# Layer norms and router steps of two batches taken in one chain, in a two-layer cross-attention and feed-forward kernel

## The diff under test

The chains of 15 steps run in nine iterations rather than fourteen: `LN_IN` and `LN_OUT` list which batches' "in" and "out" norms each chain takes, up to six tiles in one. The working tiles get a slot for every chain, so that no chain waits for the use of an older one. The router runs in five groups rather than eight (`ROUTED`), three of them of two batches; its transposes, evacuations, products and marks take four tiles at once, and `t2` is twice as wide. In layer 1 the gathers of batches 6 and 7 are issued together at step 5 of iteration 0, and the adding of the gathered rows goes ahead of the chain that needs them.

```diff
         LN_LEN = 15
+        LN_IN = {-4: (0,), -3: (1,), -2: (2, 3), 0: (4, 5), 2: (6, 7)}
+        LN_OUT = {2: (0,), 4: (1, 2), 6: (3, 4), 8: (5, 6), 9: (7,)}
+        CHAINS = sorted(set(LN_IN) | set(LN_OUT))
+        ROUTED = {3: (0,), 5: (1, 2), 7: (3, 4), 9: (5, 6), 10: (7,)}
+        GROUPS = sorted(ROUTED)
         PER_LAYER = dict(
-            ln_step=LN_LEN * (B + 6), st_done=16 * B, exp_done=16 * B, a_done=16 * B, red_done=16 * B, pv_done=4 * B,
+            ln_step=LN_LEN * len(CHAINS), st_done=16 * B, exp_done=16 * B, a_done=16 * B, red_done=16 * B, pv_done=4 * B,
...
-        LNB = -4
+
+        def chain_tiles(b):
+            return [(t, "in", n) for n in LN_IN.get(b, ()) for t in (2 * n, 2 * n + 1)] + \
+                   [(t, "out", n) for n in LN_OUT.get(b, ()) for t in (2 * n, 2 * n + 1)]
+
+        def chain_of(table, n):
+            return next(CHAINS.index(b) for b in table if n in table[b])
+
+        def column(c, kind, t):
+            return next(i for i, (u, k, n) in enumerate(chain_tiles(CHAINS[c])) if u == t and k == kind)
...
-            return (b + 5,) if s == 1 and ok(b + 5) and b >= 1 else ()
+            return (6, 7) if (b, s) == (0, 5) else ()
...
-        def ln_cols(b):
-
-            return (0 if ok(b + 4) else 2), (4 if ok(b - 2) else 2)
+        def routed_tiles(b):
+            return slice(2 * ROUTED[b][0], 2 * ROUTED[b][-1] + 2)
 
...
-                if s == 7 and ok(b - 2):
-                    n = b - 2
-                    pool.wait_ge(*upto("ln_step", L, LN_LEN * (b - LNB + 1)))
-                    for i in range(2):
-                        t = 2 * n + i
-                        last = G.tensor_scalar(xn[:, t, :], x[:, t, :], nw[:, b % 2, 1, 2 + i:3 + i], nmr[:, b % 2, 2 + i:3 + i], ALU.mult, ALU.add)
+                for n in LN_OUT.get(b, ()) if s == 7 else ():
+                    k = chain_of(LN_OUT, n)
+                    pool.wait_ge(*upto("ln_step", L, LN_LEN * (k + 1)))
+                    for t in (2 * n, 2 * n + 1):
+                        j = column(k, "out", t)
+                        last = G.tensor_scalar(xn[:, t, :], x[:, t, :], nw[:, k, 1, j:j + 1], nmr[:, k, j:j + 1], ALU.mult, ALU.add)
                     last.then_inc(sm("xn2_ready"), 1)
                     pool.wait_ge(*upto("xn2_ready", L, n + 1))
-                if L == 0 and s == (1 if b < B else 7) and ok(b - 4):
-                    n = b - 4
-                    t = slice(2 * n, 2 * n + 2)
-                    pool.wait_ge(sm("pos_red"), n + 1)
+                if L == 0 and s == (1 if b < B else 7) and b - 1 in ROUTED:
+                    g = GROUPS.index(b - 1)
+                    first, last_n = ROUTED[b - 1][0], ROUTED[b - 1][-1]
+                    t = slice(2 * first, 2 * last_n + 2)
+                    pool.wait_ge(sm("pos_red"), g + 1)
                     pl(G.tensor_scalar(ebase[:, t], m1[:, t], -float(REG), float(E8 * REG), ALU.mult, ALU.add))
                     pl(G.tensor_tensor(ebase[:, t], posf[:, t], ebase[:, t], ALU.add))
                     pl(G.tensor_copy(slot[:, t], ebase[:, t]))
-                    for k in (2 * n, 2 * n + 1):
+                    for k in range(t.start, t.stop):
...
-            c0, c1 = ln_cols(b)
-            c = slice(c0, c1)
-            ve, y, a, hv = (nw[:, b % 2, i, c] for i in range(4))
             if u >= LN_LEN:
                 return
+            k = CHAINS.index(b)
+            tiles = chain_tiles(b)
+            c = slice(0, len(tiles))
+            ve, y, a, hv = (nw[:, k, i, c] for i in range(4))
             if ln_steps[0]:
                 dve.wait_ge(sm("ln_step"), ln_steps[0])
             ln_steps[0] += 1
             if u == 0:
-                for i in range(c0, c1):
-                    t = 2 * (b + 4) + i if i < 2 else 2 * (b - 2) + i - 2
-                    if i == 0 and L == 0:
-                        dve.wait_ge(sm("ld_x", 0 if b + 4 < 2 else 1), 16)
-                    if i == 2:
-                        dve.wait_ge(*upto("x_done", L, b - 1))
-                    if i == 0 and L == 1:
-                        dve.wait_ge(sm("combined"), b + 5)
-                    last = V.bn_stats(stat[:, b % 2, i, :], x[:, t, :])
+                if L == 1 and k == 0:
+                    dve.wait_ge(*upto("xn2_ready", 0, B))
+                for i, (t, kind, n) in enumerate(tiles):
+                    if kind == "in" and L == 0 and t % 2 == 0:
+                        dve.wait_ge(sm("ld_x", 0 if n < 2 else 1), 16)
+                    elif kind == "in" and t % 2 == 0:
+                        dve.wait_ge(sm("combined"), n + 1)
+                    elif kind == "out":
+                        dve.wait_ge(*upto("x_done", L, n + 1))
+                    last = V.bn_stats(stat[:, k, i, :], x[:, t, :])
             elif u == 1:
-                for i in range(c0, c1):
-                    last = V.bn_aggr(mv[:, b % 2, i, :], stat[:, b % 2, i, :])
+                for i in range(len(tiles)):
+                    last = V.bn_aggr(mv[:, k, i, :], stat[:, k, i, :])
...
-                if ok(b + 2):
-                    dve.wait_ge(*upto("xn_ready", L, b + 3))
-                if ok(b - 4):
-                    dve.wait_ge(*upto("xn2_ready", L, b - 3))
                 last = V.tensor_scalar(y.bitcast(I32), a.bitcast(I32), -1.0, float(0x5F3759DF), ALU.mult, ALU.add)
...
-                if L == 1 and s == 7 and ok(b + 5):
-                    m = b + 5
+                for m in LN_IN.get(b + 1, ()) if L == 1 and s == 7 else ():
                     dve.wait_ge(sm("gathered", m), 32)
...
-                    if ok(b + 4) or ok(b - 2):
+                    if b in CHAINS:
                         ln_dve(dve, L, b, 2 * s + r)
...
-                if L == 0 and s == 1 and ok(b - 3):
-                    m = b - 3
-                    dve.wait_ge(sm("lg_evac"), m + 1)
-                    for t in (2 * m, 2 * m + 1):
+                if L == 0 and s == 1 and b in ROUTED:
+                    dve.wait_ge(sm("lg_evac"), GROUPS.index(b) + 1)
+                    tt = routed_tiles(b)
+                    for t in range(tt.start, tt.stop):
                         last = V.max(v8[:, t, :], lg[:, t, :])
                     last.then_inc(sm("top"), 1)
-                if L == 0 and s in (2, 3, 4) and ok(b - 3):
-                    m = b - 3
-                    tt = slice(2 * m, 2 * m + 2)
+                if L == 0 and s in (2, 3, 4) and b in ROUTED:
+                    g = GROUPS.index(b)
+                    tt = routed_tiles(b)
+                    k = tt.stop - tt.start
                     if s == 2:
-                        dve.wait_ge(sm("top"), m + 1)
-                        if m == 0:
+                        dve.wait_ge(sm("top"), g + 1)
+                        if g == 0:
                             dve.wait_ge(sm("consts"), 7)
-                        dl(V.tensor_tensor(tmp[:, tt, :], lg[:, tt, :], v8[:, tt, 0:1].to_broadcast([P, 2, E8]), ALU.is_equal))
-                        V.tensor_tensor(tmp[:, tt, :], tmp[:, tt, :], epri[:, :].unsqueeze(1).to_broadcast([P, 2, E8]), ALU.mult).then_inc(sm("pri"), 1)
+                        dl(V.tensor_tensor(tmp[:, tt, :], lg[:, tt, :], v8[:, tt, 0:1].to_broadcast([P, k, E8]), ALU.is_equal))
+                        V.tensor_tensor(tmp[:, tt, :], tmp[:, tt, :], epri[:, :].unsqueeze(1).to_broadcast([P, k, E8]), ALU.mult).then_inc(sm("pri"), 1)
                     elif s == 3:
-                        dve.wait_ge(sm("pri"), m + 1)
+                        dve.wait_ge(sm("pri"), g + 1)
                         V.reduce_max(m1[:, tt], tmp[:, tt, :], AX.X).then_inc(sm("first"), 1)
                     else:
-                        dve.wait_ge(sm("first"), m + 1)
-                        V.tensor_tensor(oh[:, tt, :], tmp[:, tt, :], m1[:, tt].unsqueeze(2).to_broadcast([P, 2, E8]), ALU.is_equal).then_inc(sm("oh_done"), 1)
...
-                if L == 1 and s == 0 and ok(b - 3):
-                    m = b - 3
+                for m in ROUTED.get(b, ()) if L == 1 and s == 0 else ():
...
-                if L == 0 and s == 0 and ok(b - 3):
-                    n = b - 3
-                    pe.wait_ge(*upto("xn2_ready", 0, n + 1))
+                if L == 0 and s == 0 and b in ROUTED:
+                    pe.wait_ge(*upto("xn2_ready", 0, ROUTED[b][-1] + 1))
                     take()
-                    for t in range(TPB):
-                        last = T.transpose(misc[:, P * t:P * t + P], xn[:, 2 * n + t, :], ident[:, :])
+                    tt = routed_tiles(b)
+                    for i, t in enumerate(range(tt.start, tt.stop)):
+                        last = T.transpose(misc[:, P * i:P * i + P], xn[:, t, :], ident[:, :])
                     last.then_inc(sm("t2_done"), 1)
-                    free.append((sm("t2_evac"), n + 1))
-                if L == 0 and s == 1 and ok(b - 3):
-                    n = b - 3
+                    free.append((sm("t2_evac"), GROUPS.index(b) + 1))
```

(107 more changed lines are left out.)

## The program it belongs to

```python
def _layernorm(x, axis=-1, eps=1e-05):
    m = jnp.mean(x, axis=axis, keepdims=True)
    v = jnp.var(x, axis=axis, keepdims=True)
    return (x - m) / jnp.sqrt(v + eps)
...
# attention, both layers: 16 heads of 8, 256 queries against 256 keys of ctx, per batch
scores = jnp.einsum('bhqd,bhkd->bhqk', qh, kh) * scale
weights = jax.nn.softmax(scores, axis=-1)
out = jnp.einsum('bhqk,bhkd->bhqd', weights, vh)
...
# L0_ffn: each token goes through the one expert of eight with the largest logit
logits = flat @ Wr
top_vals, top_idx = jax.lax.top_k(logits, TOP_K)
weights = jax.nn.softmax(top_vals, axis=-1)
...
x = x + _L0_xattn_ref(_layernorm(x, axis=-1), ctx_1024, ctx_1024, L0_xattn_w_out, L0_xattn_b_out)
x = x + _L0_ffn_ref(_layernorm(x, axis=-1), L0_ffn_Wr, L0_ffn_W1, L0_ffn_W2)
x = x + _L1_xattn_ref(_layernorm(x, axis=-1), ctx_1024, ctx_1024, ...)
x = x + _L1_ffn_ref(_layernorm(x, axis=-1), L1_ffn_w_gate, L1_ffn_w_up, L1_ffn_w_down)
```

## Where the time went without the edit

| | |
|---|---|
| time, median of 3 runs | 501.14 us (500.69 to 501.56) |
| profiled execution, span | 500.4 us |
| VectorE (DVE) busy | 378.9 us, 76%, 1216 instructions |
| TensorE (PE) busy | 360.4 us, 72%, 3001 |
| ScalarE (ACT) busy | 261.1 us, 52%, 526 |
| GpSimd (POOL) busy | 159.3 us, 32%, 351 |

### One profiled run, no edit

How to read it: one execution, slowest core, us unless ns; L and a number is a source line. 1 busy time by engine, 2 the same in 40 slices (tenths; PEclk the granted TensorE clock), 3 DMA queues, 4 the chain that set the end, 5 groups by cost and what they waited for, 6 DMA issues and landing times.

```text
span 500.4 us, 9468 instructions
## 1 busy us (share of the span) xinstructions
PE 360.4 (72%) x3001; PEld 236.1 (47%) x3001; DVE 378.9 (76%) x1216; ACT 261.1 (52%) x526; POOL 159.3 (32%) x351
## 2 busy tenths in 40 slices
PE   0238999999999548999813889999999815950037
PEld 0112566666665335989701246666665403410037
DVE  7699999999973554574346999999999352789892
ACT  1110477767778126334301067777787712699841
POOL 0832234546553277300073334453432010000000
PEclk9999999999999658999965579999999975985559
DMA  8156343233311012145124113221210000000002
GB/s 220 44 143 236 108 111 96 74 97 108 94 45 60 5 57 61 49 174 191 48 63 107 42 44 79 65 63 52 58 45 2 3 1 0 1 0 0 0 2 84
DMA packets 54175, 34.14 MB, mean 68 GB/s; under 512 B 4950, under 2 KB 51030, under 8 KB 54126
## 3 DMA queue, kind: packets, MB, share of 16 engines
q1 hardware_dynamic: 48862, 29.47, 20.1%
q10 hardware_dynamic: 4240, 1.97, 1.6%
q0 software_dynamic: 1024, 2.10, 1.4%
HBM read 16.26 MB, written 10.49 MB: 53 GB/s over the span
## 4 chain that ended last, share of the span: by engine, by line
PE 47%; DVE 20%; issue 13%; ACT 6%; DMA 5%; POOL 5%; SPq 2%; ACTq 1%; POOLq 0%; DVEq 0%
PE ps L755 10%; PE ps L722 8%; PE ps L742 7%; DVE mx L642 6%; PE ps L995 3%; DMA qstack<-mt 3%; PE ps L1207 3%; PE ps L986 3%; PE ps L1201 3%; DVE am L1116 2%; PE ps L792 2%; DVE kstack L1132 1%; PE ps L780 1%; PE ps L818 1%; PE ps L771 1%
## 5 line engine op out<-in xcount | busy, mean ns | idle before, releaser
L642 DVE TENSOR_REDUCE mx<-ps 128x2 f32<-128x512 f32 x256 | 172.8, 686 | 9.4 <-PE ps L742 9.0
L513 ACT ACTIVATE ex<-ps 128x512 f32<-128x512 f32 x256 | 137.8, 603 | 24.5 <-PE ps L722 23.1
L742 PE MATMUL ps<-kstack,qstack 122*128 122x256 bf16 x512 | 95.3, 302 | 13.1 <-DVE mx L642 8.5
L722 PE MATMUL ps<-qstack,kstack 128*128 128x256 bf16 x512 | 80.9, 279 | 4.7 <-ACT ex L513 3.2
L755 PE MATMUL ps<-ex,vpad 128*32 128x256 f32 x1024 | 68.5, 385 | 0.1
L742 PEld LDWEIGHTS ps<-kstack,qstack 122*128 122x128 bf16 x512 | 45.8, 102 | 45.3 <-DVE mx L642 32.8
L722 PEld LDWEIGHTS ps<-qstack,kstack 128*128 128x128 bf16 x512 | 46.5, 100 | 23.7 <-ACT ex L513 11.6
L1207 PE MATMUL ps<-w3t,kstack 128*128 128x128 f32 x96 | 13.2, 309 | 39.0 <-ACT kstack L1088 39.0
L755 PEld LDWEIGHTS ps<-ex,vpad 128*32 128x32 f32 x1024 | 26.7, 109 | 24.8 <-issue 11.1
L490 POOL TENSOR_SCALAR xn<-x,nw,nmr 128x128 f32<-128x128 f32 x32 | 14.1, 447 | 57.4 <-DVE nmr L604 57.1
L1207 PEld LDWEIGHTS ps<-w3t,kstack 128*128 128x128 f32 x96 | 13.0, 224 | 39.9 <-ACT kstack L1088 39.9
(11 more groups left out here) (189 smaller groups left out, 628.0 us busy)
## 6 DMA issues: line engine op xcount, KB each, us to landing
kstack<-kd SPq DMA_DIRECT2D x32, 192.0 KB, 3.0
qstack<-qparts SPq DMA_DIRECT2D x96, 64.0 KB, 2.6
w<-in_L_ffn_W SPq DMA_DIRECT2D x16, 256.0 KB, 3.1
kd<-c SPq DMA_DIRECT2D x6, 512.0 KB, 2.7
kd<-c SPq DMA_DIRECT2D x6, 384.0 KB, 3.6
ot<-xs_d SPq DMA_DIRECT2D x23, 64.0 KB, 1.8
ys_d<-on SPq DMA_DIRECT2D x23, 64.0 KB, 1.6
ctxt<-in_ctx SPq DMA_DIRECT2D x4, 256.0 KB, 6.3
```

The lines of the kernel that those rows point to most:

```text
L513: C.activation(ex[:, n % 4, r, :, :], st_bank[u % 3][:, :].rearrange("p (k q) -> p k q", k=2), ACT.Exp, scale=ISQ).then_inc(sm("exp_done"), 1)
L642: V.reduce_max(mx[:, n % 2, :, r, p], a_bank[u % 3][:, :].rearrange("q (t k) -> q t k", t=2), AX.X).then_inc(sm("red_done"), 1)
L722: last = T.matmul(st_bank[u % 3][:, S * t:S * t + S], kstack[:, b % RING, r, s, P * t:P * t + P], qstack[:, b % RING, s, :], start=(t == 0 ...
L742: last = T.matmul(a_bank[u % 3][:, S * t:S * t + S], qstack[0:MROW, n % RING, p, P * t:P * t + P], kstack[0:MROW, n % RING, r, p, :], star ...
```

## Forecast, written ahead of the run

It took VectorE and TensorE, side by side with little room, to bound both attention stages. A gain of 4.0 us less 1.6 us of stalls gave net 2.4 us, 501.1 to 498.7 us; range 494.0 to 503.0.

## On the chip

Run time went up by 2.3%.

The changed kernel took 513.05 us (median of 4 runs, 512.11 to 513.99) against 501.35 us before: 1.0228 times as long, 95% interval 1.0207 to 1.0248. The profiled span went from 500.4 to 512.0 us.

What follows compares the result with a forecast made beforehand.

Steps and rivals of the forecast that it cites:

- VectorE loses about 9.1 us of work: Attention stages and router: narrow VectorE operations removed, 7.8 us from four chains per layer over two layers, 1.3 us from router groups.
- each of eight batches freed of a norm chain gains 0.5 us: Attention stages of both layers: only part of VectorE's saving reaches the end, 0.5 us per freed batch, 4.0 us in all.
- One wait of 0.61 us of TensorE for VectorE in one batch: Attention, one batch: visible wait for VectorE, beside 0.60 us for ScalarE, given where a freed TensorE meets its own limit.
- wider statistics cost 1.6 us: Attention: two batches' statistics in one step cost 0.4 us more, 0.2 us of it stalling TensorE, eight times.
- The strongest way to the other side: Layer 1's start: VectorE stalls 3.7 us on earlier gathers, TensorE idle, freed batches give half; 504.5 us in all.

## Looking back

### Why the prediction was wrong

The forecast was a gain of 2.4 us; the kernel took 11.7 us more. The main cause: pairing the router made the end of layer 0 later, where the experts wait for the router's last rows. With the router paired alone and every norm as before the kernel took 509.3 us, 7.8 of the 11.7 us (in its profile 1.7 us lie in layer 1, with the clock at half for a time). At the end of layer 0 the loss has two parts.

- Pairing strung GpSimd's scatters of rows together and held them back. Six scatters at 1 us and 0.30 us between were left behind the router's last mark, where four were before, and the last began at 195.4 us rather than 188.2. With only the scatters moved in the changed kernel, all pairs kept, it took 508.3 us instead of 513.1: 4.7 of the 11.7 us. In the profiles of these two kernels 2.1 us of the gain lie between the last mark and the first expert's activation and 0.9 up to the attention's last sum, while 0.7 are lost between that sum and the mark. But 1.7 us are the clock among the first experts, and 1.0 us lies ahead of batch 1, where no scatter runs yet, so not all of the 4.7 us is shown to be the scatters' own.
- Two batches pass through the router's last steps together, each step with twice the work: 3.1 us between the last sum and the last mark, which moving the scatters did not give back.

The difference between the two profiled executions (11.6 us) by place:

- The last sum of layer 0's attention: 1.3 us late. Batch 6's sum was 3.3 us late. Of this 1.4 us had come by the first maximum of batch 7. Then four scatters in a row stood ahead of batch 7's work on GpSimd: from that maximum to batch 6's sum it took 28.2 us, 26.3 before and 27.2 with the scatters moved. 2.0 us came back in the last batch, where one norm chain less runs (9.4 us rather than 11.4, and 11.5 again with batches 5 and 6 taken apart).
- From that sum to the router's last mark: 14.8 us instead of 11.7. Here hardly anything runs beside the chain, and two batches' rows, transposes and logits pass through each step before the next can start. With only the scatters moved it was 15.5 us; with batches 5 and 6 taken apart as well, 11.6.
- From the last mark to the first expert's activation: 2.1 us more, by the scatters. With only these moved it took 15.0 us, as before.
- From the first activation to the third: 1.7 us, while the granted clock was at half; 1.0 us more up to the first gather. Neither is shown to come from the change. With the scatters moved the clock did not fall there, but it also fell with only the norms ahead of the attention paired, where no scatter was late, and in the kernel before with shorter chains, where nothing is paired. The stretch from the third activation to the first gather, 51.0 us before, took 51.7 us or more in every other profile.
- Layer 1: 0.7 us less in the start, 1.6 more from batch 1 to batch 7, 0.7 at the last sum, 1.0 at the last norms. With only the norms ahead of the attention paired the 1.6 us was 0.3. Against that kernel the loss lies between the first maxima of batches 4 and 6 (29.6 us rather than 28.3), where norms behind the attention are paired; which of their steps costs it was not isolated.

The steps of the prediction, in its order:

- That VectorE loses about 9.1 us of work, at 0.07 us for a narrow operation: the size was about right. From batch 1 to batch 7 its busy time fell by 3.8 us in layer 0 and 2.9 in layer 1, and an operation on six columns held it for 0.08 us.
- That each of eight batches freed of a norm chain gains 0.5 us, 4.0 in all: this step failed. From batch 1 to batch 7 layer 0 took 83.4 us before and 85.2 after. Taking six narrow operations out of each chain of the kernel before, and moving nothing, left it at 83.5, so VectorE does not set the pace even though it is busy for 96% of the time. VectorE's idle time ahead of its maxima, ended by TensorE, doubled from 9.0 to 18.3 us. One wait of 0.61 us of TensorE for VectorE in one batch had been read as a limit.
- That wider statistics cost 1.6 us, as VectorE's longer step stalls TensorE: a loss of about this size is there, but in layer 0 it came mostly another way. Between the first maxima of batches 6 and 7 it took 15.6 us rather than 14.1. TensorE waited there for 0.88 us, until GpSimd had written the rows of two batches, a wait that the kernel before does not have, and the router's transposes and logits of four tiles took 0.66 and 1.06 us rather than 0.44 and 0.61. With the router paired alone there was no such wait, and it took 14.8 us. What the wider statistics cost by themselves no run isolates.
- The strongest way to the other side was named as a stall of VectorE on gathers at the start of layer 1. It did not come: from the first gather to batch 1's maximum it took 34.8 us, 35.5 before, and with only the earlier gathers and the paired norms ahead of the attention the kernel took 502.6 us, a ratio of 1.0015.
- What was left out altogether: the end of layer 0, where steps run one behind another and 3.1 us were lost, and GpSimd, whose four scatters in one place the diff shows. The sum had no term for either. By place the two make about 6 of the 11.6 us.

### What to carry to other kernels

Pairing small steps saves an engine's time only where that engine sets the pace; busy for 96% of a stretch is not yet that, and a run with some of its work left out and nothing moved tells. Where steps wait for one another, at the start and the end of a pipeline, a pair makes each step wait for the later of two batches: there, pair nothing, and shorten the chain instead (six steps fewer gave 4.8 us here, for less exact norms). When several small DMAs come to be issued together by one engine, count its 1.3 us for each, and see what stands behind them in that engine's order and who waits for the last.

### What the runs showed of the hardware that was not expected

TensorE's granted clock can fall to half just after dense work has begun. In the changed kernel it did so for 3.4 us among the first experts, right after a stretch at full clock in which the engine was busy for 3.06 us of 6.8. With only the norms ahead of the attention paired it was busy for 5.69 us of 10.4 before the fall, and in the kernel before with shorter chains for 5.44 of 10.2. Five of the eight profiles show a fall there and three do not, the one of the kernel before among them. From the first activation to the third it took 4.0 to 4.6 us in the five and 2.9 us in the three, and a difference of 1.1 to 1.7 us is as much as several of those studied here. One profile of each kernel is therefore not enough to put such a difference down to the change.
